# A fourth bank for scores, a modulation in four pieces, moved steps and a last tile in two half-width banks

## The chip, the cores and the metric
The kernel runs as one program on the 8 NeuronCores of one Trainium2 chip. Each pair of cores takes one of four samples, each core half of its 512 tokens; the cores exchange nothing. The time is the device time in microseconds of the slowest core, as a median of several runs.

## The reference, cut to what matters
Two layers of a modulated transformer, all in float32. Layer 0 attends without a mask over 8 heads of 8 columns, layer 1 causally over 32 query heads on 8 key heads of 16 columns; both have a feed-forward part that sums low-rank experts.

```python
mod = (_silu(c) @ wmod).reshape(4, 6, 1, -1)
sa, ca, ga, sb, cb, gb = (mod[:, i] for i in range(6))
ga = (2 * (ga >= 0) - 1) * jnp.maximum(jnp.abs(ga), 0.25)   # gb likewise
h = _layernorm(x) * (1 + ca) + sa
x = x + ga * attention(h)
h = _layernorm(x) * (1 + cb) + sb
x = x + gb * (base(h) + experts(h))       # both layers, one after the other
```

## The kernel before, in words
TensorE, VectorE, ScalarE, GpSimd and the queue of SyncE each run an instruction list written out by hand. PSUM has eight banks, named X0 to X2, K0 to K2, T and A. `job_table` (line 85) gives every use of a bank (a job) its bank and its turn; `free(eng, job)` waits until the job before it in that bank is read, `filled` until TensorE has written it, `drained` until it is read. Moving a job in TensorE's order therefore needs the same move in the table and in the order of its reader.

**Modulation.** The six modulation vectors of a layer are made in pairs: pair n is a sum `ms{n}` over four chunks of 128 rows of `wmod` (`mod_sum`, line 1144). Pair 1 is the gates of layer 0. ScalarE copies it (`mod_rows`, line 619), GpSimd bounds it in four steps (`bounded_gates`, line 504), then `rows_out` (line 365) writes it to DRAM from ScalarE's queue and `rows_to_all` (line 373) reads it back on SyncE's queue, spread over all partitions, into `gate`. GpSimd then multiplies `wo0`, `wbase`, `wB` and the bias by the gates (`gated`, line 520), splits `wbase` and `war` into a high and a low part, and only after that, in its program order, makes the deviations of the second norm (`deviation(1, q)`, line 565). VectorE's `normed(1, 0)` needs that deviation, TensorE's `turned(1, 0)` (line 1456) needs `normed(1, 0)`.

**Attention, both layers.** Scores are made twice. In query-major form (`query_major0/1`, jobs `x0.n`, `x1.n`, banks X) VectorE takes row maxima of them; these are split into two parts and turned by TensorE (`maxima_turned`, jobs `mx`, bank T) and copied by ScalarE into extra rows of the query stack. In key-major form (`key_major0/1`, jobs `e0.u`, `e1.u`, banks K0 to K2 in turn) the product carries the negated maximum with it, and ScalarE takes the exponential (lines 712, 813). `values0/1` (lines 1285, 1592) multiply the exponentials with the values into bank A; ScalarE copies the result, TensorE turns the strips (`strips_turned`, jobs `pk`, line 1601) and VectorE divides (`divided`, at maxima product numbers `DIVIDED1`). The loop over units u runs over 32 key-major products in layer 0 and 48 in layer 1; `ahead0/1` say how many query-major products have been issued by then. `BETWEEN0` and `BETWEEN1` list what else is put behind unit u, in the same order on TensorE and ScalarE: `mx` turned maxima, `ms` and `pm` a modulation pair or a part of it, `pk` strips, `q` a block of queries, `sk` and `sq` key and query stacks, `tr` turned outputs. `ROWS_OUT0` says behind which exponential ScalarE writes pairs 1 and 2 to DRAM. At lines 1552 and 1561 to 1568 the products wait for stacks and for turned maxima.

**After attention 0.** TensorE's order from line 1456 on alternates the turned tiles of the second norm with products of high and low parts (`base_high0`, `base_low0`), the router and expert products (`experts0`), and the turned expert weights (`weighted_turned`, line 1447).

**The last tile.** `y3.1` (lines 1685 to 1697) gathers 512 columns for the last 128 tokens in one bank; VectorE adds them to the residual in two halves (line 1140) and SyncE writes each half out (line 468). Between the products of the end, dummy products (`keep_clock`, line 1175) fill waits.

Of the kernel before, what the change touches and what calls it, by code (L numbers as in the profile page):

```python
# [25 lines left out]
TT = N // P  # L26
# [48 lines left out]
BETWEEN0 = [(3, "pm", 1, 0), (4, "pm", 1, 1), (6, "mx", 2), (9, "ms", 2),  # L75
            (14, "mx", 3), (22, "mx", 4), (23, "pk", 0)]
ROWS_OUT0 = {8: 1, 10: 2}
UNITS1 = KV * len(KM1)

BETWEEN1 = [(0, "q", 2, 0), (1, "mx", 0, 1), (1, "q", 2, 1), (2, "q", 3, 0), (3, "q", 3, 1), (4, "sk", 1, 2), (6, "sq", 2, 0), (8, "mx", 1, 0),  # L80
            (10, "mx", 1, 1), (12, "sq", 2, 1), (14, "sk", 1, 3), (16, "sq", 3, 0), (18, "mx", 2, 0), (20, "sq", 3, 1), (22, "mx", 2, 1),
            (25, "ms", 5), (28, "tr", 0), (30, "mx", 3, 0), (34, "mx", 3, 1), (38, "tr", 1), (45, "tr", 2)]


def job_table():
# [3 lines left out]
    def add(job, bank, reads=1):  # L89
        n, r = jobs.get(bank, 0), reads_done.get(bank, 0)  # L90
        table[job] = (bank, n, r, r + reads)
        jobs[bank], reads_done[bank] = n + 1, r + reads
# [6 lines left out]
    for n in range(STEPS * 2 * TT):  # L99
        add(f"x0.{n}", f"X{n % 3}")  # L100
        add(f"e0.{n}", f"K{n % 3}")
# [24 lines left out]
    for n in range(STEPS * len(QM1)):  # L126
        add(f"x1.{n}", f"X{(n + 1) % 3}", len(QM1[n % len(QM1)][2]))
        add(f"e1.{n}", f"K{n % 3}")
# [16 lines left out]
    add("y3.0", "X1"), add("y3.1", "K0", 2), add("w3", "K1")  # L145
# [10 lines left out]
def ahead1(unit):  # L156
    return min(STEPS * len(QM1), 10 + 4 * (unit + 1), 12 + unit + min(unit // 3, 4))


DIVIDED1 = [n for n in (ahead1(6 * kh + 10) for kh in range(KV)) if n < STEPS * len(QM1)]  # L160
# [6 lines left out]
def build(nc, t):  # L167
    with ExitStack() as ctx:
# [141 lines left out]
        def bank(job):  # L310
            return ps[JOBS[job][0]]
# [40 lines left out]
        def column_parts(u):  # L352

            return [slice(0, D // 2), slice(D // 2, D)] if u == UT - 1 else [slice(0, D)]
# [31 lines left out]
        def _(sp):  # L386
# [77 lines left out]
            for u in range(UT):  # L464
                parts = column_parts(u)
                for i, part in enumerate(parts):
                    drained(sp, f"y3.{u}", len(parts) - 1 - i)
                    sp.dma_start(t["out"][u * P:(u + 1) * P, part], xq[:, u, part]).then_inc(ld["out"], 16)
# [149 lines left out]
        def _(act):  # L618
# [84 lines left out]
            for u in range(UNITS0):  # L703
# [11 lines left out]
                if u < 2:  # L715
# [3 lines left out]
                                      "pm": lambda n, part: mod_rows(n) if part else None})  # L719
# [115 lines left out]
        def _(dve):  # L835
# [300 lines left out]
            for u in range(UT):  # L1136
                dve.wait_ge(s_xb, TT + u + 1)
                filled(dve, f"y3.{u}")
                for part in column_parts(u):
                    dve.tensor_tensor(xq[:, u, part], xq[:, u, part], bank(f"y3.{u}")[:, part], ALU.add).then_inc(drain(f"y3.{u}"), 1)  # L1140

        @block.tensor
        def _(pe):
# [200 lines left out]
            for u in range(UNITS0):  # L1344
# [5 lines left out]
                if u >= 7 and u % 4 == 3:  # L1350
# [4 lines left out]
                                      "pm": lambda n, part: mod_sum(n, (2 * part, 2 * part + 1)),  # L1355
# [115 lines left out]
            experts0(3)  # L1471
            weighted_turned(0)
            base_low0(2)
            low_rank0(0)
            base_high0(3, (0, 1, 2, 3))
# [208 lines left out]
            wide_low(bank("y3.0")[:, :], token_tile(0), h3L, w_hi, False)  # L1684
            free(pe, "y3.1")
            wide_high(bank("y3.1")[:, :], token_tile(1), h3R, w_hi, w_lo, (0, 1))
# [5 lines left out]
            wide_high(bank("y3.1")[:, :], token_tile(1), h3R, w_hi, w_lo, (2, 3))  # L1692
# [3 lines left out]
            pe.matmul(bank("y3.1")[:, :], hwT[:, 1, :], wB[:, :], start=False, stop=False)  # L1696
            wide_low(bank("y3.1")[:, :], token_tile(1), h3L, w_hi, True).then_inc(fill("y3.1"), 1)
# [70 lines left out]
```

## Time and profile before
| what | us |
|---|---|
| median of 3 runs (lowest, highest) | 201.06 (200.07, 201.09) |
| the profiled execution, its own time | 201.28 |
| span of its slowest core, 7 | 199.4 |
| spans of all cores | 197.1 to 199.4 |
| TensorE busy, core 7 | 182.0 |
| VectorE, ScalarE, GpSimd busy, core 7 | 114.2, 94.7, 78.7 |

One execution was recorded; unless a row says otherwise it is core 7's, and times count from the span's start. A line of the timeline gives start, duration, engine, source line, operation, output and inputs by name, shapes and count; a bracket gives the idle time just before it and what ended it. A product's duration has a tail of some 0.16 us that overlaps with the next one, so the pace is read from start to start. In windows, PEclk is the share of 2.4 GHz that TensorE was granted. The first attention stage runs from about 26 to 64 us, the second from 112 to 170 us, the last feed-forward part from 179 us.

### The profile page before, as it was taken

The page shows a single profiled execution, that of the slowest core. Times are in us where ns is not written, and L with a number is a line of the kernel's source. Part 1 is how long each engine was busy: PE and PEld are TensorE (multiplying, and loading weights), DVE is VectorE, ACT ScalarE, POOL GpSimd, SP SyncE. Part 2 cuts the span into 40 slices and gives each one's busy share as a digit, 9 for nine tenths or more (in the row PEclk, how much of TensorE's full clock was granted, in tenths as well). Part 3 has the DMA queues.
Part 4 walks back from the last instruction along what each step waited for, and adds up shares of the span by engine and source line. Part 5 has one row for each costly group of instructions (what it writes and reads, how often), then busy time and mean ns, then how long its engine had stood idle before and what let it go on. Part 6 is the DMA issues. An engine that isn't in the chain of part 4 may idle for free. (4 is left out here: it accounts for less than half of the span.)

```text
span 199.4 us, 3754 instructions; the slowest of 8 cores (197.1 to 199.4 us)
## 1 busy us (share of the span) xinstructions
PE 182.0 (91%) x1378; PEld 124.9 (63%) x1378; DVE 114.2 (57%) x344; ACT 94.7 (47%) x184; POOL 78.7 (39%) x110
## 2 busy tenths in 40 slices
PE   3788999989989989999999899979999989999993
PEld 3646577455544358976598587657666666458871
DVE  0723179795840787589961794866774731155342
ACT  4914187646787243210213664846884767212210
POOL 7520000240699936204420000703999990316000
PEclk9996999999999999999999999999999999999999
DMA  6999699405999993591159400029300300000002
GB/s 146 267 290 324 212 288 322 137 12 120 329 330 209 194 232 124 121 260 40 56 109 274 148 0 0 3 58 217 99 0 2 91 17 3 0 0 3 0 0 105
DMA packets 13907, 25.64 MB, mean 129 GB/s; under 512 B 2029, under 2 KB 5121, under 8 KB 13890
## 3 DMA queue, kind: packets, MB, share of 16 engines
q1 hardware_dynamic: 13578, 25.39, 45.6%
q8 instruction: 11, 0.18, 0.4%
q10 hardware_dynamic: 312, 0.02, 0.1%
q14 instruction: 6, 0.05, 0.1%
HBM read 24.34 MB, written 0.54 MB: 125 GB/s over the span
## 5 line engine op out<-in xcount | busy, mean ns | idle before, releaser
L813 ACT ACTIVATE PR<-K 128x512 f32<-128x512 f32 (+2 forms) x48 | 23.5, 530 | 9.8 <-PE K L1574 9.5
L955 DVE TENSOR_REDUCE mpad<-X 128x1 f32<-128x512 f32 x32 | 20.3, 685 | 4.6 <-PE X L1248 4.5
L1090 DVE CUSTOM_DVE_ANT_0 war<-X,maskq 128x512 f32<-128x512 f32 (+3 forms) x32 | 15.0, 487 | 10.1 <-PE X L1553 10.1
L712 ACT ACTIVATE PR<-K 128x512 f32<-128x512 f32 x32 | 17.7, 601 | 6.3 <-PE K L1266 5.7
L1553 PE MATMUL X<-KS,QS 96*128 96x512 f32 (+2 forms) x48 | 19.2, 426 | 0.5 <-ACT KS L663 0.4
L1572 PE MATMUL K<-QS,KS 128*128 128x512 f32 (+2 forms) x48 | 19.2, 413 | 0.0
L1090 DVE CUSTOM_DVE_ANT_0 wqk<-X,maskq 128x512 f32<-128x512 f32 (+3 forms) x32 | 15.0, 489 | 3.4 <-PE X L1553 3.3
L1266 PE MATMUL K<-QS,KS 128*128 128x512 f32 x32 | 13.2, 442 | 0.6 <-ACT PR L712 0.6
L522 POOL TENSOR_TENSOR wbase<-wbase,gate 128x512 f32<-128x512 f32 x8 | 10.0, 1281 | 8.4 <-DMA gate<-mod_rows 8.4
L658 ACT ACTIVATE QS<-T 32x512 fp32r<-32x512 f32 (+1 forms) x17 | 10.1, 592 | 6.2 <-PE T L1561 3.6
L1248 PE MATMUL X<-KS,QS 96*128 96x512 f32 x32 | 12.2, 411 | 0.1
L1574 PE MATMUL K<-maskk,identb 128*128 128x128 bf16 (+1 forms) x48 | 11.9, 247 | 0.0
L1180 PE MATMUL K<-ident 128*128 128x128 f32 x44 | 8.7, 366 | 3.4 <-POOL mpad L486 3.4
L512 POOL TENSOR_SCALAR otok<-raw 128x256 f32<-128x256 f32 x1 | 1.1, 1097 | 27.2 <-ACT raw L627 27.2
L1180 PEld LDWEIGHTS K<-ident 128*128 128x128 f32 x44 | 7.9, 270 | 4.7 <-POOL mpad L486 3.4
L1592 PE MATMUL A<-PR,vals 128*32 128x256 f32 (+3 forms) x256 | 10.4, 302 | 0.5 <-ACT PR L813 0.3
L512 POOL TENSOR_SCALAR hT<-wv 128x256 f32<-128x256 f32 x1 | 1.1, 1082 | 23.2 <-PE A L1502 23.2
L1572 PEld LDWEIGHTS K<-QS,KS 128*128 128x128 f32 x48 | 9.1, 190 | 1.6 <-issue 0.6
L1592 PEld LDWEIGHTS A<-PR,vals 128*32 128x32 f32 x256 | 7.4, 109 | 4.3 <-DVE otok L977 1.7
L563 POOL TENSOR_TENSOR x<-x,gbias 128x512 f32<-128x512 f32 x4 | 5.2, 1290 | 12.4 <-DVE oT L1030 8.6
L532 POOL TENSOR_TENSOR w_lo<-wbase,w_hi 128x512 fp32r<-128x512 f32 x8 | 10.0, 1280 | 0.0
L1553 PEld LDWEIGHTS X<-KS,QS 96*128 96x128 f32 x48 | 8.9, 197 | 1.6 <-DVE mpad L1090 1.0
(286 smaller groups left out, 434.1 us busy)
## 6 DMA issues: line engine op xcount, KB each, us to landing
wmod<-in_wmod SPq DMA_DIRECT2D x10, 1024.0 KB, 10.9
wmod<-in_wmod SPq DMA_DIRECT2D x4, 512.0 KB, 8.8
wmod<-mod_rows SPq DMA_DIRECT2D x3, 512.0 KB, 5.7
x<-in_x SPq DMA_DIRECT2D x4, 256.0 KB, 3.8
wbase<-in_wbase SPq DMA_DIRECT2D x1, 1024.0 KB, 14.4
gate<-mod_rows SPq DMA_DIRECT2D x2, 512.0 KB, 6.4
wq<-in_wq SPq DMA_DIRECT2D x1, 1024.0 KB, 14.1
wo<-in_wo SPq DMA_DIRECT2D x4, 256.0 KB, 13.5
```

The source lines that it names most:

```text
L658: act.activation(dst, src, ACT.Copy).then_inc(drain(job), 1)
L712: act.activation(pr_slots[:, u % PR_SLOTS, :], bank(f"e0.{u}")[:, :], ACT.Exp).then_inc(drain(f"e0.{u}"), 1)
L813: act.activation(PR[:, kh % 2, o:o + w], bank(f"e1.{u}")[:, 0:w], ACT.Exp, scale=HD1 ** -0.5)\
L955: dve.tensor_reduce(maxima_of(s % 2, 0)[:, qt, k:k + 1], bank(job)[:, :], AX.X, ALU.max).then_inc(drain(job), 1)
L1090: dve.tensor_tensor_reduce(out=junk[n % 2][:, o:o + w], in0=bank(job)[:, o:o + w], in1=maskq[:, N - w:N], scale=1.0, scalar=-BIG, op0=ALU. ...
L1180: pe.matmul(bank(job)[:, 0:P], ident[:, :], ident[:, :], start=True, stop=True)
L1248: pe.matmul(bank(job)[:, :], QS0[0:STACK, h // 2, qt * P:(qt + 1) * P], KS[0:STACK, h, :], start=True, stop=True).then_inc(fill(job), 1)
L1266: pe.matmul(bank(job)[:, :], KS[:, h, kt * P:(kt + 1) * P], QS0[:, h // 2, :], start=True, stop=True)\
L1553: pe.matmul(bank(job)[:, 0:len(ks) * w].rearrange("p (k n) -> p k n", k=len(ks)), QS[0:STACK, g, pr, tq, :], KS[0:STACK, 2 * g + ks[0]:2 * ...
L1572: pe.matmul(dst, KS[:, kh, kt * P:(kt + 1) * P], QS[:, g, pr:pr + n_pr, kt:TT, :], start=True, stop=False)
L1574: pe.matmul(dst[:, :, 0, :], identb[:, :], maskk[:, None, :].to_broadcast([P, n_pr, 2 * OWN]), start=False, stop=True).then_inc(fill(job), 1)
L1592: mm = pe.matmul(dst, vals[:, at:at + STRIP], own, start=(kt == 0), stop=(kt == TT - 1))
```

## The change
- `BETWEEN0`: pair 1 (`pm`) comes in four pieces of one chunk behind units 3, 4, 5 and 6, not in two pieces of two chunks behind 3 and 4; the last piece lies behind the turned maxima of unit 6. Strips of group 0 (`pk`) move from unit 23 to 25.
- `ROWS_OUT0`: ScalarE writes pair 1 behind unit 10 and pair 2 behind 11, not behind 8 and 10.
- `score_bank`: from unit 24 (layer 0) and 36 (layer 1) on, when no query-major product is left, key-major products rotate over K0, K1, K2 and X0.
- `BETWEEN1`: query blocks of groups 2 and 3 move forward, turned maxima, stacks and most later steps one unit back.
- `DIVIDED1`: divisions 0 to 3 come two maxima products earlier.
- Behind the second norm, `base_low0(2)` comes before `weighted_turned(0)`, and `base_high0(3)` is cut in two around `low_rank0(0)`.
- The last tile is gathered in two banks of 256 columns, K0 and K2, each closed by its own low products.

```diff
-BETWEEN0 = [(3, "pm", 1, 0), (4, "pm", 1, 1), (6, "mx", 2), (9, "ms", 2),
-            (14, "mx", 3), (22, "mx", 4), (23, "pk", 0)]
-ROWS_OUT0 = {8: 1, 10: 2}
+BETWEEN0 = [(3, "pm", 1, 0), (4, "pm", 1, 1), (5, "pm", 1, 2), (6, "mx", 2), (6, "pm", 1, 3), (9, "ms", 2),
+            (14, "mx", 3), (22, "mx", 4), (25, "pk", 0)]
+ROWS_OUT0 = {10: 1, 11: 2}
-BETWEEN1 = [(0, "q", 2, 0), (1, "mx", 0, 1), (1, "q", 2, 1), (2, "q", 3, 0), (3, "q", 3, 1), (4, "sk", 1, 2), (6, "sq", 2, 0), (8, "mx", 1, 0),
-            (10, "mx", 1, 1), (12, "sq", 2, 1), (14, "sk", 1, 3), (16, "sq", 3, 0), (18, "mx", 2, 0), (20, "sq", 3, 1), (22, "mx", 2, 1),
-            (25, "ms", 5), (28, "tr", 0), (30, "mx", 3, 0), (34, "mx", 3, 1), (38, "tr", 1), (45, "tr", 2)]
+BETWEEN1 = [(0, "q", 2, 0), (1, "q", 2, 1), (1, "mx", 0, 1), (1, "q", 3, 0), (2, "q", 3, 1), (5, "sk", 1, 2), (7, "sq", 2, 0), (9, "mx", 1, 0),
+            (11, "mx", 1, 1), (13, "sq", 2, 1), (15, "sk", 1, 3), (17, "sq", 3, 0), (19, "mx", 2, 0), (21, "sq", 3, 1), (23, "mx", 2, 1),
+            (25, "ms", 5), (28, "tr", 0), (31, "mx", 3, 0), (34, "mx", 3, 1), (38, "tr", 1), (45, "tr", 2)]
+def score_bank(n, alone):
+    return f"K{n % 3}" if n < alone else ("K0", "K1", "K2", "X0")[(n - alone) % 4]
-        add(f"e0.{n}", f"K{n % 3}")
+    for n in range(STEPS * 2 * TT):
+        add(f"e0.{n}", score_bank(n, 24))
-        add(f"e1.{n}", f"K{n % 3}")
+    for n in range(UNITS1):
+        add(f"e1.{n}", score_bank(n, 36))
-    add("y3.0", "X1"), add("y3.1", "K0", 2), add("w3", "K1")
+    add("y3.0", "X1"), add("y3.1", "K0"), add("y3.2", "K2"), add("w3", "K1")
-DIVIDED1 = [n for n in (ahead1(6 * kh + 10) for kh in range(KV)) if n < STEPS * len(QM1)]
+DIVIDED1 = [n - 2 for n in (ahead1(6 * kh + 10) for kh in range(KV)) if n < STEPS * len(QM1)]
...
             experts0(3)
+            base_low0(2)
             weighted_turned(0)
-            base_low0(2)
+            base_high0(3, (0, 1))
             low_rank0(0)
-            base_high0(3, (0, 1, 2, 3))
+            base_high0(3, (2, 3))
...
-            wide_high(bank("y3.1")[:, :], token_tile(1), h3R, w_hi, w_lo, (0, 1))
+            last = [(bank(f"y3.{1 + i}")[:, 0:HALF], part) for i, part in enumerate(column_parts(1))]
+            def last_high(cs):
+                for c in cs:
+                    for w in (w_hi, w_lo):
+                        for dst, part in last:
+                            pe.matmul(dst, h3R[:, c, token_tile(1)], w[:, c, part], start=(c == 0 and w is w_hi), stop=False)
...
-            pe.matmul(bank("y3.1")[:, :], hwT[:, 1, :], wB[:, :], start=False, stop=False)
-            wide_low(bank("y3.1")[:, :], token_tile(1), h3L, w_hi, True).then_inc(fill("y3.1"), 1)
+            for i, (dst, part) in enumerate(last):
+                pe.matmul(dst, hwT[:, 1, :], wB[:, part], start=False, stop=False)
+                for c in range(CH):
+                    mm = pe.matmul(dst, h3L[:, c, token_tile(1)], w_hi[:, c, part], start=False, stop=(c == CH - 1))
+                mm.then_inc(fill(f"y3.{1 + i}"), 1)
```

## Rows read from the trace of the kernel before
**Rows 1.** The view of the cores: span and mean granted clock of each.
```profile
core 1: 197.1 us, clock 1.000
...
core 7: 199.4 us, clock 0.991
```
**Rows 2.** Timeline, TensorE, units 3 to 6 (start, duration, what, idle before).
```profile
35.03 1.07 PE L1158 MATMUL A<-wmod,silu 128*32 128x256 f32 x16
...
40.64 0.66 PE L1256 MATMUL T<-ident,mpad 128*128 128x128 f32 x4 [0.60 <-DVE mpad L906]
```
**Rows 3.** Timeline, ScalarE, with the DMA issues of its queue (ACTq), 38 to 47 us.
```profile
38.15 0.38 ACT L627 ACTIVATE raw<-A 128x256 f32<-128x256 f32 x1 [0.91 <-PE A L1158]
...
43.48 0.91 ACTq L371 DMA_DIRECT2D mod_rows<-raw  x1
...
46.53 0.60 ACT L712 ACTIVATE PR<-K 128x512 f32<-128x512 f32 x1
```
**Rows 4.** Timeline, GpSimd (POOL), 41 to 70 us.
```profile
41.78 0.73 POOL L518 TENSOR_TENSOR raw<-raw,otok 128x256 f32<-128x256 f32 x1
51.48 1.29 POOL L522 TENSOR_TENSOR wo<-wo,gate 65x512 f32<-65x512 f32 x1 [8.97 <-DMA gate<-mod_rows]
...
69.56 0.18 POOL L496 TENSOR_TENSOR vareps<-mv,epscol 128x1 f32<-128x1 f32 x1
```
**Rows 5.** Timeline, VectorE (DVE) and TensorE, 68 to 72 us.
```profile
68.90 0.18 DVE L848 BATCH_NORM_AGGREGATE mv<-st 128x2 f32<-128x6 f32 x1
...
70.49 0.75 DVE L882 SCALAR_TENSOR_TENSOR PR<-PR,rstd,wmod 128x512 f32<-128x512 f32 x1 [0.55 <-POOL rstd L498]
...
69.76 1.10 PE L1379 MATMUL K<-wo,oT 65*128 65x512 f32 x2
71.38 0.63 PE L1204 MATMUL T<-ident,PR 128*128 128x128 f32 x4 [0.52 <-DVE PR L882]
```
**Rows 6.** Windows, core 0: stretch, length, TensorE busy, granted clock, DMA share, GB/s.
```profile
9.00:11.00 2.00, 0.83 (x8) 0.90 0.97 320
11.00:13.00 2.00, 2.00 (x13) 0.50 0.94 291
13.00:15.00 2.00, 2.00 (x17) 0.75 0.95 267
```
**Rows 7.** Timeline, TensorE, first turned tile: core 0, then core 1.
```profile
10.17 0.55 PE L1193 MATMUL X<-ident,PR 128*128 128x128 f32 x3 [2.03 <-ACT PR L680]
...
9.24 0.55 PE L1193 MATMUL X<-ident,PR 128*128 128x128 f32 x3 [1.10 <-ACT PR L680]
```
**Rows 8.** Timeline, core 1: the gates' write and their first use.
```profile
41.44 0.91 ACTq L371 DMA_DIRECT2D mod_rows<-raw  x1
...
47.56 1.29 POOL L522 TENSOR_TENSOR wo<-wo,gate 65x512 f32<-65x512 f32 x1 [7.09 <-DMA gate<-mod_rows]
```
**Rows 9.** Timeline, TensorE, 87 to 162 us: its waits where steps move.
```profile
87.37 0.44 PE L1447 MATMUL T<-ident,oT 128*128 128x128 f32 x2 [0.32 <-DVE oT L1030]
...
120.89 0.66 PE L1561 MATMUL T<-ident,mpad 128*128 128x128 f32 x4 [0.40 <-DVE mpad L906]
...
127.92 0.36 PE L1208 MATMUL T<-hTR,pick 128*96 128x256 f32 x1 [0.28 <-ACT KS L663]
...
134.10 0.66 PE L1561 MATMUL T<-ident,mpad 128*128 128x128 f32 x4 [1.01 <-DVE mpad L906]
...
148.72 0.48 PE L1553 MATMUL X<-KS,QS 96*128 96x512 f32 x1
149.33 1.29 PE L1592 MATMUL A<-PR,vals 128*32 128x256 f32 x32
...
161.71 1.29 PE L1592 MATMUL A<-PR,vals 128*32 128x256 f32 x32 [0.33 <-ACT PR L813]
```
**Rows 10.** Groups of TensorE in 180 to 200 us, and timeline of VectorE's end.
```profile
L1681 PE MATMUL X<-QS,KS 128*128 128x256 f32 x12 | 1.6, 282 | 0.0
...
196.35 0.75 DVE L1140 TENSOR_TENSOR xq<-xq,K 128x256 f32<-128x256 f32 x2 [1.10 <-PE K L1400]
```

More of the change, by code:

```diff
@@ L464, in _ @@
             for u in range(UT):
-                parts = column_parts(u)
-                for i, part in enumerate(parts):
-                    drained(sp, f"y3.{u}", len(parts) - 1 - i)
+                for i, part in enumerate(column_parts(u)):
+                    drained(sp, f"y3.{u + i}")
                     sp.dma_start(t["out"][u * P:(u + 1) * P, part], xq[:, u, part]).then_inc(ld["out"], 16)
@@ L718, in _ @@
                 between(BETWEEN0, u, {"ms": mod_rows, "mx": maxima0, "pk": lambda g: None,
-                                      "pm": lambda n, part: mod_rows(n) if part else None})
+                                      "pm": lambda n, part: mod_rows(n) if part == CH - 1 else None})
                 if u in ROWS_OUT0:
@@ L1137, in _ @@
                 dve.wait_ge(s_xb, TT + u + 1)
-                filled(dve, f"y3.{u}")
-                for part in column_parts(u):
-                    dve.tensor_tensor(xq[:, u, part], xq[:, u, part], bank(f"y3.{u}")[:, part], ALU.add).then_inc(drain(f"y3.{u}"), 1)
+                for i, part in enumerate(column_parts(u)):
+                    job = f"y3.{u + i}"
+                    filled(dve, job)
+                    dve.tensor_tensor(xq[:, u, part], xq[:, u, part], bank(job)[:, 0:part.stop - part.start], ALU.add)\
+                        .then_inc(drain(job), 1)
         @block.tensor
@@ L1354, in _ @@
                 between(BETWEEN0, u, {"ms": mod_sums, "mx": maxima_turned0,
-                                      "pm": lambda n, part: mod_sum(n, (2 * part, 2 * part + 1)),
+                                      "pm": lambda n, part: mod_sum(n, (part,)),
                                       "pk": strips_turned0})
@@ L1684, in _ @@
             wide_low(bank("y3.0")[:, :], token_tile(0), h3L, w_hi, False)
+            last = [(bank(f"y3.{1 + i}")[:, 0:HALF], part) for i, part in enumerate(column_parts(1))]
[4 more added lines that the diff above has]
+                            pe.matmul(dst, h3R[:, c, token_tile(1)], w[:, c, part], start=(c == 0 and w is w_hi), stop=False)
             free(pe, "y3.1")
-            wide_high(bank("y3.1")[:, :], token_tile(1), h3R, w_hi, w_lo, (0, 1))
+            free(pe, "y3.2")
+            last_high((0, 1))
             free(pe, "w3")
@@ L1691, in _ @@
             mm.then_inc(fill("w3"), 1)
-            wide_high(bank("y3.1")[:, :], token_tile(1), h3R, w_hi, w_lo, (2, 3))
+            last_high((2, 3))
             pe.wait_ge(s_wg, 2 * (CH + 1))
```

## The prediction

> **What bounds the kernel now.** I read the cores first. The time is that of the slowest core. Core 7 ends at 199.4 us with a mean granted clock of 0.991, core 1 at 197.1 us at 1.000 [rows 1]. I take core 7, on which the profiled time of 201.28 us hangs: its span and 1.9 us around it. The median of the three runs, 201.06 us, is 0.2 us lower; the sum below is made against 201.28 us.
>
> On core 7 TensorE is busy nearly throughout, so only its own instructions, its waits and its clock count. Its timeline shows few waits, and for each the question is what it hangs on. Two kinds matter. In both attention stages TensorE stands before turned maxima, stacks and value products [rows 2, 9]. Between them it stands before the first turned tile of the second norm: the product before it starts at 69.76 us and needs 1.10 us with a tail of some 0.2 us, so it is through at 70.6 us; the transpose starts at 71.38 us [rows 5]. That wait is short, but what ends it decides this case.
>
> **The chain that ends it.** Pair 1 of the modulation holds the gates. ScalarE copies its sums at 38.15 us and writes them out at 43.48 us [rows 3]; between lie four GpSimd steps that are done at 41.78 + 0.73 = 42.51 us [rows 4]. So the issue at 43.48 us does not wait for the gates but for its place in ScalarE's order, behind the exponential of unit 8. From there 8.0 us go by until GpSimd has the gates (wo gated from 51.48 us), and it then works without a gap until the deviation of tile 0 at 69.56 us, 18.1 us later [rows 4]. VectorE had the statistics at 68.90 + 0.18 = 69.08 us, so GpSimd is already 0.4 us late; VectorE's second normalising step starts at 70.49 us, TensorE's transpose at 71.38 us [rows 5]. Hence this transpose starts 27.9 us after the gates' write is issued, whatever TensorE does before. Whatever is won in the first attention stage ends in a longer wait there; whatever delays the write is lost in full.
>
> **The change, part by part.** First layer, pair 1 in four pieces. A piece of half the size costs about 0.54 us instead of 1.07 us [rows 2]. Maxima products 12 to 15 reach VectorE 0.5 to 1.0 us sooner. By adding up the starts, the turned maxima of unit 6 move from 40.64 us, where they had waited 0.60 us [rows 2], to about 39.6 us. But the fourth piece of 0.5 us now lies behind them, so what follows is only 0.5 us sooner, and the sums are complete at 40.5 instead of 38.1 us; ScalarE first copies the maxima, then the sums at about 40.6 us, and the gates are bounded 4.4 us later (38.15 to 42.51 us before), at 45.0 us.
>
> The write moves from unit 8 to unit 10. Between these lies pair 2's whole sum, for which ScalarE waits: its exponential of unit 10 starts at 46.53 us [rows 3], 0.5 us less in the new kernel, 46.0 us. **The gates' write goes out at 46.0 us instead of 43.48 us: +2.5 us.** The gates are ready at 45.0 us, so they do not add to it. Bounds: 2.2 us, if unit 10 comes another 0.3 us sooner, and 2.8 us, if nothing of the 0.5 us is won. On SyncE the read back of the gates, pair 3's load and the weights behind it move by the same 2.5 us, the second write follows at once; none of these has a reader before 64 us. GpSimd's 18.1 us of work keep their length, so the transpose starts at 73.9 us.
>
> Fourth score bank in the first layer, and strips of group 0 at unit 25 instead of 23: I estimate that they take away up to 0.8 us of short waits for ScalarE. It does not enter the sum: TensorE arrives at the transpose at 70.6 - 0.5 - 0.8 = 69.3 us and stands until 73.9 us, 4.6 us instead of 0.75 us. Cover for these 1.3 us is that wait; were the gates in time, they would be worth nothing either, as GpSimd's chain ends at the same time.
>
> **The clock.** Core 0 stood 2.03 us before its product at 10.17 us [rows 7]. In the windows around it the granted clock is 0.90, 0.50 and 0.75 [rows 6]: of six microseconds 0.4 + 2.0 + 1.0 = 3.4 us at the lower level of 1.2 GHz, which cost 1.7 us. Core 1 stood 1.10 us at the same place [rows 7] and kept its clock [rows 1]. A wait of 4.6 us is longer than either, so I expect a fall here, and behind it only dense products, which run at half speed until the clock is back: +1.7 us. Bounds: 0, if it holds, and 2.6 us, if the low stretch covers half as much work again. The Trainium skill says the same in "TensorE: Matmul & The Clock Gate", section "What's actually happening": the low clock is the default and activity releases it. By that rule the sum would be the one with the fall.
>
> Second norm and experts: the turned weights of pair 0 move behind one block of low products. Their wait of 0.32 us [rows 9], 0.4 us from start to start, goes, covered by 0.9 us of products; the low-rank product behind it, which waits for ScalarE's copy, gets two high products as cover. -0.4 us, bounds 0 and -0.5 us. What is next late is VectorE's second tile of the next norm, about 0.2 us behind TensorE's new arrival, which is why I go no further.
>
> Second attention stage. (a) A query block of 0.8 us now runs before the second turned maxima: the 0.40 us at 120.89 us [rows 9] go. (b) Stack 2 is made one unit later and the first value products lie between it and the next query stack: the 0.28 us at 127.92 us, 0.4 us from start to start, go. (c) The turned maxima that waited 1.01 us at 134.10 us [rows 9] come a unit later, behind some 0.6 us of products, and the maxima turned two units earlier now stand after two products that VectorE needs, which feeds it 0.35 us sooner: -0.9 us. (d) Divisions two products earlier: the value products start at 149.33 us, 0.61 us behind the start of a maxima product that ends, tail and all, after 0.48 us [rows 9], of which 0.3 us count; -0.3 us. (e) Turned maxima beside value products, the fourth bank: the largest wait in the tail, 0.33 us at 161.71 us, is for ScalarE's exponential [rows 9], not for a bank, so the bank gets little; -0.4 us with the rest of (a), bounds 0 and -0.8 us. Together -0.4 - 0.4 - 0.9 - 0.3 - 0.4 = -2.4 us; query block 3 joined to the others saves one more change between kinds of product, which I take at 0.2 us, the estimate from 120 to 125 us: -2.6 us. Bounds: -1.7 us, if VectorE is next late by what (c) gives, and -3.4 us. ScalarE's and VectorE's queues have room: each moved step keeps its reader a unit or more away.
>
> Last tile in half-width banks. Twelve products of 256 columns take 1.6 us with one tail of 0.28 us [rows 10], 0.12 us each, so 24 of them for 12 of twice the width cost at most 0.1 us more, and two more changes of kind some 0.2 us. TensorE ends 0.3 us later; but the first of VectorE's two additions, together 0.75 us from 196.35 us [rows 10], is then done before, which takes 0.33 us off. Sum 0, bounds -0.2 and +0.2 us.
>
> **Sum.** 201.28 + 2.5 + 1.7 - 0.4 - 2.6 + 0 = 202.5 us; less the 0.2 us between this execution and the median, 202.3 us.
>
> **The rivals.** *Clock holds.* The gates are late, but the clock stays up: 202.3 - 1.7 = 200.6 us. For it: core 1's 1.10 us passed without a fall [rows 1, 7]. Against it: the longer wait of core 0 brought one [rows 6, 7].
>
> *The gates are not late, or GpSimd has slack* (the other side). On core 1 the write goes out at 41.44 us and wo is gated from 47.56 us, 6.1 us later and not 8.0 us [rows 8]. If the slow core's 1.9 us came from a collision of its read with the other cores' loads and the later write escapes it, the shift is 2.5 - 1.9 = 0.6 us, the wait of TensorE about 2.7 us. Then 202.3 - 1.9 = 200.4 us, and 198.7 us without a fall. It decides from a landing under 6.5 us. Against it: the other cores' loads move by the same amount.
>
> *VectorE next late.* With TensorE up to 2.6 us ahead, the maxima in the second attention stage become the wait themselves and (a) to (d) give half: 202.3 + 1.2 = 203.5 us. Against it: by the starts that I added up, only the maxima of unit 11 come within 0.2 us of VectorE.
>
> **How the numbers follow.** Forecast 0.66, clock holds 0.10, gates not late 0.13, VectorE next late 0.11. 0.5% of 201.06 us, 1.0 us, is about what a measurement of this kernel can tell from no change. The forecast, 202.3 us with about 0.8 us of spread, gives 0.41 to slower and 0.25 to no difference; the clock rival 0.07 to no difference and 0.03 to faster; the gates rival 0.05 and 0.08; the last 0.11 to slower. Faster 0.11, same 0.37, slower 0.52. The range reaches down past the first two rivals with a fall, and up to the last with its bounds: 200.0 to 204.0 us.
>
> **What would show it.** The profile of the changed kernel should show the gates' write at about 46.0 us, wo gated from about 54 us, TensorE idle for 3 to 5 us before the first turned tile of the second norm, a granted clock below 1 behind it on the slow cores, and no wait over 0.4 us before turned maxima in the second attention stage. If wo is gated before 52 us, the main step is wrong; if the idle time is there and the clock stays at 1, only the size is.

## The result, and the profile after

| | us |
|---|---|
| after, median of 4 runs (lowest, highest) | 205.01 (204.41, 205.64) |
| before, measured beside it | 201.07 |
| ratio after to before, 95% interval | 1.02 (1.0145 to 1.0255) |
| profiled execution after | 204.41 |
| span of its slowest core, 2 | 202.6 |

The change makes the kernel slower, as forecast, but by 3.9 us and not by 1.2 us: the forecast of 202.3 us and its range, which ended at 204.0 us, were too low. In some executions of any of these kernels all cores of a die run some per cent longer at a lower granted clock; the medians in this document include them, the ratios leave them out.

The view of the cores, after:

```profile
core 0: 200.9 us, clock 0.983
core 1: 200.3 us, clock 0.983
core 2: 202.6 us, clock 0.983
...
core 7: 200.9 us, clock 0.992
```

Before, core 1 stood at 1.000 and core 7 at 0.991 [rows 1]. Now no core is left at 1.000. The place shows in the timelines of core 2, first ScalarE with its DMA issues and GpSimd, then TensorE:

```profile
38.11 0.60 ACT L718 ACTIVATE PR<-K 128x512 f32<-128x512 f32 x1 [0.87 <-PE K L1274]
39.42 0.59 ACT L664 ACTIVATE QS<-T 32x512 fp32r<-32x512 f32 x1 [0.71 <-PE T L1264]
40.04 0.38 ACT L633 ACTIVATE raw<-A 128x256 f32<-128x256 f32 x1
...
45.39 0.60 ACT L718 ACTIVATE PR<-K 128x512 f32<-128x512 f32 x1
45.41 1.05 ACTq L378 DMA_DIRECT2D mod_rows<-raw  x1
```

```profile
43.68 0.74 POOL L524 TENSOR_TENSOR raw<-raw,otok 128x256 f32<-128x256 f32 x1
53.13 1.29 POOL L528 TENSOR_TENSOR wo<-wo,gate 65x512 f32<-65x512 f32 x1 [8.71 <-DMA gate<-mod_rows]
```

```profile
30.44 0.48 PE L1274 MATMUL K<-QS,KS 128*128 128x512 f32 x1
...
67.86 1.10 PE L1387 MATMUL K<-wo,oT 65*128 65x512 f32 x2
72.98 1.09 PE L1212 MATMUL T<-ident,PR 128*128 128x128 f32 x4 [4.03 <-DVE PR L888]
...
78.99 0.82 PE L1212 MATMUL K<-ident,PR 128*128 128x128 f32 x4
...
82.83 0.60 PE L1212 MATMUL T<-ident,PR 128*128 128x128 f32 x4
```

These answer to [rows 3], [rows 4] and [rows 5]. The gates are ready at 43.68 + 0.74 = 44.42 us, their write goes out at 45.41 us, GpSimd gates `wo` from 53.13 us, and TensorE stands for 4.03 us before the first turned tile of the second norm. The bracket names VectorE; VectorE's step itself had stood 4.06 us for GpSimd's `rstd`. On the other cores the wait is 2.97 to 4.33 us. Behind it the clock is down, in the windows of core 2 (busy times of TensorE, its weight loads, VectorE, ScalarE and GpSimd; the column before the last two is the granted clock):

```profile
70.00:72.00 2.00, 0.00 (x0) 0.00 (x0) 0.00 (x0) 0.00 (x0) 1.90 (x3) 1.00 1.10 187
72.00:74.00 2.00, 1.02 (x5) 1.05 (x6) 1.84 (x4) 0.00 (x0) 0.19 (x1) 0.65 1.03 242
74.00:76.00 2.00, 2.00 (x4) 0.83 (x3) 1.71 (x3) 1.09 (x2) 0.56 (x1) 0.50 0.88 325
76.00:78.00 2.00, 2.00 (x6) 1.61 (x5) 1.63 (x4) 0.00 (x0) 1.76 (x3) 0.50 0.43 111
78.00:80.00 2.00, 2.00 (x11) 1.60 (x11) 0.75 (x1) 0.15 (x1) 1.06 (x2) 0.64 0.65 180
```

**Where the 3.1 us between the two spans lie.** Core 7 before, core 2 after, each stretch from start to start of the instructions named:

| stretch | before | after | difference | forecast |
|---|---|---|---|---|
| start to first score product | 31.90 | 30.44 | -1.46 | 0 |
| to the gates' write | 11.58 | 14.97 | +3.39 | +2.5 |
| to `wo` gated | 8.00 | 7.72 | -0.28 | 0 |
| to first turned tile, second norm | 19.90 | 19.85 | -0.05 | 0 |
| to its third | 6.96 | 9.85 | +2.89 | +1.7 |
| to its fourth | 4.54 | 4.54 | 0 | 0 |
| to first turned tile, third norm | 12.89 | 12.45 | -0.44 | -0.4 |
| to its second | 2.30 | 3.05 | +0.75 | 0 |
| to its last | 6.29 | 6.30 | +0.01 | 0 |
| to first turned tile, fourth norm | 75.21 | 74.02 | -1.19 | -2.6 |
| to its second | 5.17 | 5.13 | -0.04 | 0 |
| to the end | 14.69 | 14.23 | -0.46 | 0 |

The sum is +3.1 us, the difference of the unrounded spans (202.55 and 199.43 us). The first line is not the change's: core 7 before had a fall of the clock near its start (0.50 from 17 to 20 us), as core 0 had one earlier [rows 6], and in this execution after no core had one. Without that line the change costs 4.6 us on such a core. From the first score product to the write the cores agree within 0.02 us in both kernels, but for core 6 after (15.69 us), so different cores compare well here. From the write to `wo` gated, the landing, they do not: 6.1 to 8.1 us before, 6.6 to 8.0 us after.

### The profile page after: what moved, and what is told of

Its sections match the earlier page's. It is cut to its first block and busy times, and to the rows that moved or that the text cites. A ratio compares the mean times of both kernels' runs of the same rounds, so it can differ in the third digit from the quotient of the medians.

```text
span 202.6 us, 3783 instructions; the slowest of 8 cores (200.3 to 202.6 us)
## 1 busy us (share of the span) xinstructions
PE 184.0 (91%) x1392; PEld 126.9 (63%) x1392; DVE 114.5 (57%) x344; ACT 93.9 (46%) x184; POOL 78.7 (39%) x110
## 5 line engine op out<-in xcount | busy, mean ns | idle before, releaser
L819 ACT ACTIVATE PR<-K 128x512 f32<-128x512 f32 (+2 forms) x45 | 22.3, 536 | 4.2 <-PE K L1583 3.9
L718 ACT ACTIVATE PR<-K 128x512 f32<-128x512 f32 x30 | 16.6, 600 | 7.4 <-PE K L1274 6.8
L1581 PE MATMUL K<-QS,KS 128*128 128x512 f32 (+2 forms) x45 | 17.7, 407 | 0.0
L1274 PE MATMUL K<-QS,KS 128*128 128x512 f32 x30 | 12.6, 449 | 0.5 <-ACT QS L664 0.4
L1188 PE MATMUL K<-ident 128*128 128x128 f32 x44 | 8.2, 350 | 3.4 <-POOL mpad L492 3.4
L1583 PE MATMUL K<-maskk,identb 128*128 128x128 bf16 (+1 forms) x45 | 11.1, 247 | 0.0
L888 DVE SCALAR_TENSOR_TENSOR PR<-PR,rstd,wmod 128x512 f32<-128x512 f32 x10 | 7.5, 748 | 5.6 <-POOL rstd L504 5.6
L1188 PEld LDWEIGHTS K<-ident 128*128 128x128 f32 x44 | 7.4, 256 | 4.7 <-POOL mpad L492 3.4
L502 POOL TENSOR_TENSOR vareps<-mv,epscol 128x1 f32<-128x1 f32 x14 | 2.7, 192 | 18.5 <-DVE mv L854 18.5
```

What stands on the lines that cost most here:

```text
L718: act.activation(pr_slots[:, u % PR_SLOTS, :], bank(f"e0.{u}")[:, :], ACT.Exp).then_inc(drain(f"e0.{u}"), 1)
L819: act.activation(PR[:, kh % 2, o:o + w], bank(f"e1.{u}")[:, 0:w], ACT.Exp, scale=HD1 ** -0.5)\
L1188: pe.matmul(bank(job)[:, 0:P], ident[:, :], ident[:, :], start=True, stop=True)
L1274: pe.matmul(bank(job)[:, :], KS[:, h, kt * P:(kt + 1) * P], QS0[:, h // 2, :], start=True, stop=True)\
L1581: pe.matmul(dst, KS[:, kh, kt * P:(kt + 1) * P], QS[:, g, pr:pr + n_pr, kt:TT, :], start=True, stop=False)
L1583: pe.matmul(dst[:, :, 0, :], identb[:, :], maskk[:, None, :].to_broadcast([P, n_pr, 2 * OWN]), start=False, stop=True).then_inc(fill(job), 1)
```

## The experiments

Each ratio is to the kernel before on the same chip: 201.52 us beside late write, early gates, clock held and second stage, 201.59 us beside pieces alone, weights order, short chain and combined, 201.88 us beside the others.

**The write alone.** The kernel before with one line changed:

```diff
-ROWS_OUT0 = {8: 1, 10: 2}
+ROWS_OUT0 = {10: 1, 11: 2}
```

> The kernel before with one edit: ScalarE writes pair 1 (the gates) behind unit 10 instead of 8, pair 2 behind 11 instead of 10. If the late write is the cause of the loss: the write 2.5 to 3 us later, TensorE's first turned tile of the second norm as much later, a wait of TensorE of about 3.5 us before it, a lower granted clock behind it on most cores, 4 to 6 us slower than before (ratio 1.02 to 1.03). If GpSimd's chain has slack or the clock holds: the write as late, but 0 to 2.5 us slower.

Measured: 207.24 us, ratio 1.028 (1.0219 to 1.034). This one line alone costs more than the whole change. TensorE's first and second turned tile on the slowest core, 2:

```profile
74.23 1.09 PE L1204 MATMUL T<-ident,PR 128*128 128x128 f32 x4 [3.61 <-DVE PR L882]
79.82 0.38 PE L1204 MATMUL K<-ident,PR 128*128 128x128 f32 x2
```

The write went out at 46.33 us, 14.66 us behind the first score product and not 11.58 us: +3.1 us. From there to the first turned tile 27.90 us passed, the time that passed before. The two turned tiles are 5.59 us apart instead of 3.33 us: +2.3 us for the clock. So 5.4 us are explained by two terms, against 5.7 us between the medians. The time from write to tile is as forecast, and the rival in which the read back lands sooner falls on the slowest core: landing took 8.06 us there. On core 6 it took 5.97 us, the first turned tile came 25.85 us behind the write, and its wait was 1.57 us; so the quicker landing exists, but on a core that does not set the time.

On core 2 itself a second chain arrived together with GpSimd's. VectorE's first normalising step reads the scale and shift of the second norm, pair 2, which go through DRAM too (`wmod<-mod_rows`, behind the weights in SyncE's queue):

```profile
72.53 0.75 DVE L872 SCALAR_TENSOR_TENSOR PR<-X,mv,wmod 128x512 f32<-128x512 f32 x1 [3.70 <-DMA wmod<-mod_rows]
73.33 0.75 DVE L882 SCALAR_TENSOR_TENSOR PR<-PR,rstd,wmod 128x512 f32<-128x512 f32 x1
```

VectorE stood 3.70 us for this read back and then no longer for `rstd`; GpSimd had it ready within 0.1 us of that. The other seven cores show no such wait in this run.

**The four pieces alone.** The kernel before with pair 1 in four pieces, both writes left behind units 8 and 10:

```diff
-BETWEEN0 = [(3, "pm", 1, 0), (4, "pm", 1, 1), (6, "mx", 2), (9, "ms", 2),
+BETWEEN0 = [(3, "pm", 1, 0), (4, "pm", 1, 1), (5, "pm", 1, 2), (6, "mx", 2), (6, "pm", 1, 3), (9, "ms", 2),
...
-                                      "pm": lambda n, part: mod_sum(n, (2 * part, 2 * part + 1)),
+                                      "pm": lambda n, part: mod_sum(n, (part,)),
```

> The kernel before with pair 1 alone in four pieces behind units 3, 4, 5 and 6, and both writes left where they were (behind the exponentials of units 8 and 10). Theory A (the four pieces are what makes the gates late): in the changed kernel the gates were ready 13.97 us behind the first score product, against 10.61 us before, on every core; so ScalarE, which now reaches the write behind unit 8 first, must stand at it for some 2.4 us (write at 14.0 instead of 11.57 us behind the first score product), with the exponentials of units 9 and 10 queued behind it, and the first turned tile comes 2.4 us later on the cores where GpSimd's chain ends it, with a fall of the clock behind: 4 to 5 us slower than before. Theory B (as the prediction had it: pieces of half the size bring what follows 0.5 us sooner, gates ready at 13.1 us): write 1.5 us later, units behind it 0.5 us sooner, 1.5 to 3 us slower. Theory C (the pieces are harmless, the place of the write alone did it): within 0.5 us of before.

Measured: 205.98 us, ratio 1.0239 (1.0174 to 1.0303). ScalarE of core 3:

```profile
43.89 0.60 ACT L712 ACTIVATE PR<-K 128x512 f32<-128x512 f32 x1 [1.30 <-PE K L1266]
46.01 0.91 ACTq L371 DMA_DIRECT2D mod_rows<-raw  x1
46.97 0.60 ACT L712 ACTIVATE PR<-K 128x512 f32<-128x512 f32 x1 [2.48 <-POOL raw L518]
```

ScalarE stood 2.48 us before the next exponential; its queue was held by the write, which waited for GpSimd's last bounding step. The write left 14.0 us behind the first score product on all cores, as theory A said, not at 13.1 us (B) and not unchanged (C). So each of the two edits is enough by itself to make the gates late: the pieces make them ready 3.4 us later (13.98 instead of 10.61 us behind the first score product), which sends them 2.4 us later; the moved write sends them 3.1 us later. Together they cost 3.4 us, not 5.5 us, since the later write covers the later gates. What it costs differs by core: on cores 0, 3, 5 and 6 landing took 7.7 to 8.4 us, TensorE waited 2.3 to 3.0 us and the two turned tiles were 5.7 to 6.0 us apart; on the other four it took 6.1 to 6.4 us, TensorE waited 0.8 to 1.1 us, the clock held, and they ended at 198.1 to 198.7 us.

**Gates early in the changed kernel.** The changed kernel with two pieces and the writes behind units 8 and 10 again, all else kept:

```diff
...
-ROWS_OUT0 = {10: 1, 11: 2}
+ROWS_OUT0 = {8: 1, 10: 2}
...
```

> The changed kernel with pair 1 again in two pieces behind units 3 and 4 and written out behind unit 8 (pair 2 behind 10); all else stays changed. If the late gates are the whole loss: the first turned tile where it was before, no low clock behind it, and the rest of the change shows alone, 1 to 1.5 us faster than before. Rival (the second stage's moves or the experts' order lose by themselves): as slow as before or slower, though the wait is gone.

Measured: 200.97 us, ratio 0.9955 (0.9917 to 0.9994). The whole loss is gone; what is left of the change gains. The write is back at 11.57 us. But TensorE, ahead by what the first stage gained, now stands 1.51 us on the slowest core, 4:

```profile
71.15 0.63 PE L1212 MATMUL T<-ident,PR 128*128 128x128 f32 x4 [1.51 <-DVE PR L888]
75.92 0.60 PE L1212 MATMUL K<-ident,PR 128*128 128x128 f32 x4
```

Its clock fell too (4.77 us between the tiles), as on cores 1 and 3, which waited 1.31 and 1.22 us; cores 0 and 2, which waited 1.06 and 1.00 us, kept it (3.33 us). Gains in the first attention stage that GpSimd does not follow can thus cost more than they bring.

**The clock held.** The changed kernel with 16 of the kernel's own dummy products ahead of the first turned tile (each leaves two records in the trace). They write into the bank that the tile then overwrites: added work that doesn't touch the output.

```diff
+            keep_clock("h1.0", 16)
             turned(1, 0)
```

> The changed kernel with 16 dummy products of 128 columns in the wait before the first turned tile of the second norm. If the fall of the clock costs 2.7 us: granted clock 1.00 from 70 us on, the tile as late as in the changed kernel, the products behind it at full pace, 2 to 3 us faster than the changed kernel, so still 1 to 2 us slower than before. Rival (the clock costs little, the late tile is all): within 1 us of the changed kernel.

Measured: 203.2 us, ratio 1.0088 (1.0053 to 1.0122). TensorE on the slowest core, 2:

```profile
69.26 1.10 PE L1387 MATMUL K<-wo,oT 65*128 65x512 f32 x2
70.19 3.74 PE L1188 MATMUL T<-ident 128*128 128x128 f32 x32
74.62 0.63 PE L1212 MATMUL T<-ident,PR 128*128 128x128 f32 x4 [0.69 <-DVE PR L888]
...
77.95 0.60 PE L1212 MATMUL K<-ident,PR 128*128 128x128 f32 x4
```

The dummy products fill the wait, the tile comes no sooner (27.81 us behind the write), and the two tiles are 3.33 us apart, on all eight cores within 0.02 us. The difference to the changed kernel is the clock's share: 205.0 - 203.2 = 1.8 us by the medians, 1.1% or 2.3 us by the ratios. What stays, +0.9%, is the late tile less what the rest of the change gains. On cores 3, 5 and 6 the dummy products ran past the end of the wait and pushed the tile back themselves, by 0.2 to 0.9 us; on the slowest core they did not. The 2.89 us of the table are the slowest core's; on the eight cores of the changed kernel the tiles are 4.80 to 6.01 us apart.

**GpSimd's chain two microseconds shorter.** The changed kernel, gates as late as there, with one step moved on GpSimd:

```diff
-            gp.wait_ge(s_pad, 1)
-            split_a(0, war[:, :, :])
             gp.wait_ge(s_bg, 1)
...
             deviation(1, 0)
+            gp.wait_ge(s_pad, 1)
+            split_a(0, war[:, :, :])
             deviation(1, 1)
```

> The changed kernel with one move on GpSimd: the split of the router weights (0.67 + 1.43 us) runs behind the deviation of tile 0 of the second norm instead of ahead of it. Nothing on TensorE, VectorE or ScalarE is touched, the gates are as late as in the changed kernel. Theory A (GpSimd's chain from the gates to that deviation ends TensorE's wait): from the first gated weights to the first turned tile 17.8 instead of 19.87 us on every core, TensorE's wait 1.9 instead of 4.0 us, 2.1 us faster than the changed kernel; the clock may still fall behind 1.9 us, so no more than that: about 202.9 us, 201.5 us if it holds. Theory B (VectorE's statistics or something else on that stretch is next late at once, or the wait has another cause): no gain, 205 us.

Measured: 204.45 us (203.74 to 206.88) beside 201.59 us, too spread for a ratio; only the profile decides. GpSimd of core 4, then its first two turned tiles:

```profile
53.13 1.28 POOL L528 TENSOR_TENSOR wo<-wo,gate 65x512 f32<-65x512 f32 x1 [8.90 <-DMA gate<-mod_rows]
...
69.18 0.19 POOL L502 TENSOR_TENSOR vareps<-mv,epscol 128x1 f32<-128x1 f32 x1
69.44 0.56 POOL L504 TENSOR_TENSOR rstd<-vareps,half 128x1 f32<-128x1 f32 x1
69.96 0.67 POOL L558 CAST QS<-war 128x576 fp32r<-128x576 f32 x1
```

```profile
71.31 1.09 PE L1212 MATMUL T<-ident,PR 128*128 128x128 f32 x4 [2.55 <-DVE PR L888]
77.32 0.67 PE L1212 MATMUL K<-ident,PR 128*128 128x128 f32 x4
```

From `wo` gated to the tile 18.18 us, against 19.85 us: 1.7 us sooner, on every core, where theory A said 2.1 us and B nothing. The deviation itself came 2.0 us sooner (53.13 to 69.18 us, 16.05 us instead of 18.02 us); of that 0.3 us went because VectorE's step took 1.06 us and not 0.75 us on the seven cores where it now started beside the split's cast on GpSimd. So GpSimd's program order is shown to have ended TensorE's wait. With it shorter, the read back of pair 2 comes next: seven cores stood 0.25 to 2.81 us for it, and on core 5 it, and not `rstd`, held VectorE to the end:

```profile
69.55 0.75 DVE L878 SCALAR_TENSOR_TENSOR PR<-X,mv,wmod 128x512 f32<-128x512 f32 x1 [2.81 <-DMA wmod<-mod_rows]
```

The 202.9 us of theory A did not come, for two reasons. Seven cores still waited 1.9 to 2.7 us, and on all of them the clock fell, with tiles 4.8 to 6.0 us apart; only core 6, at 1.07 us, was spared, and it ended at 196.4 us. A wait cut by half cost as much clock as the whole one. And on the slowest core, 1, another 1.3 us went between the third and the fourth norm (75.31 instead of 74.0 us), where its die ran at the third clock level of the last section; the profile of the expert order shows the same without this edit.

**The order of the expert steps alone.**

```diff
             experts0(3)
+            base_low0(2)
             weighted_turned(0)
-            base_low0(2)
+            base_high0(3, (0, 1))
             low_rank0(0)
-            base_high0(3, (0, 1, 2, 3))
+            base_high0(3, (2, 3))
```

> The kernel before with only the order of the expert steps changed (low products of tile 2 ahead of the turned weights of pair 0, high products of tile 3 in two halves). Theory A (from the two traces: the first turned tile of the third norm comes 0.44 us sooner, but TensorE then stands 0.92 instead of 0.17 us before the first value block, since ScalarE's router exponential for tiles 2 and 3 is queued behind a copy of turned weights that came later, and VectorE's residuals behind it): 0.3 us slower than before, 201.4 against 201.1 us. Theory B (the prediction's step): 0.4 us faster. They differ by 0.7 us, which five rounds can just tell.

Measured: 201.94 us, ratio 1.003 (1.0 to 1.0061), on the side of theory A; the forecast's -0.4 us (0.998) lies outside. VectorE and TensorE of core 1:

```profile
87.48 0.18 DVE L1014 TENSOR_REDUCE lsum<-lg 128x2 f32<-128x30 f32 x1 [0.96 <-ACT lg L741]
```

```profile
93.97 0.60 PE L1204 MATMUL T<-ident,PR 128*128 128x128 f32 x4
96.08 1.13 PE L1512 MATMUL K<-wv,hT 128*128 128x128 f32 x8 [0.94 <-DVE x L852]
97.04 0.60 PE L1204 MATMUL A<-ident,PR 128*128 128x128 f32 x4
```

The wait before the turned weights is gone, and from the fourth tile of the second norm to the first of the third 12.43 us pass instead of 12.89 us, as forecast. But ScalarE copies the turned weights ahead of the router exponential of tiles 2 and 3, so the exponential comes later too; VectorE waits 0.96 us for it instead of 0.53 us, everything of VectorE behind it is 0.43 us later, and the first value block waits for the residual that frees its bank: 0.94 us instead of 0.17 us. Net +0.3 us.

**The second attention stage, whole and in parts.** The kernel before with the new `BETWEEN1`, the earlier divisions and the fourth bank from unit 36 on; then each of the three alone.

```diff
-BETWEEN1 = [(0, "q", 2, 0), (1, "mx", 0, 1), (1, "q", 2, 1), (2, "q", 3, 0), (3, "q", 3, 1), (4, "sk", 1, 2), (6, "sq", 2, 0), (8, "mx", 1, 0),
+BETWEEN1 = [(0, "q", 2, 0), (1, "q", 2, 1), (1, "mx", 0, 1), (1, "q", 3, 0), (2, "q", 3, 1), (5, "sk", 1, 2), (7, "sq", 2, 0), (9, "mx", 1, 0),
...
-DIVIDED1 = [n for n in (ahead1(6 * kh + 10) for kh in range(KV)) if n < STEPS * len(QM1)]
+DIVIDED1 = [n - 2 for n in (ahead1(6 * kh + 10) for kh in range(KV)) if n < STEPS * len(QM1)]
...
-        add(f"e1.{n}", f"K{n % 3}")
+        add(f"e1.{n}", score_bank(n, 36))
```

> The kernel before with only the second attention stage changed (table of steps, divisions two products earlier, fourth bank from unit 36). By the prediction 2.6 us faster; by the changed kernel's trace, in which score product 0 to score product 38 lasted only 1.2 us less than before, 1.0 to 1.5 us faster; a ratio of 0.993 to 0.995.

> The kernel before with only the new list of steps of the second attention stage (queries, stacks, turned maxima). Read from the last turned tile of the third norm to the first turned tile of the fourth, on a core with an undisturbed clock: 75.2 us before, 74.0 us with all three parts of the second stage. Theory A (the shifted steps bring what there is, divisions and fourth bank nothing): 74.0 us. Theory B (the prediction's terms in proportion: steps -1.9 of -2.6): 74.3 us. Theory C (the steps shift a wait only, the gain is that of the bank or the divisions): 75.0 us or more.

> The kernel before with only divisions 0 to 3 of the second layer two maxima products earlier. Same stretch, 75.2 us before. Theory A (not on the path): 75.2 us. Theory B (the prediction's term): 74.9 us. Theory C (VectorE, which the maxima wait for, is pushed back by each division): 75.4 us or more, and the loss of 0.38 us that the full change showed between units 12 and 24 is theirs.

> The kernel before with only the fourth score bank of the second layer from unit 36 on. Same stretch, 75.2 us before. Theory A (the waits of the tail are for ScalarE's exponentials, which are the pace there, not for a bank): 75.1 to 75.2 us. Theory B (a bank more lets the products run ahead of ScalarE and hides its delays): 74.8 us or less.

Measured: the whole 200.58 us, ratio 0.9942 (0.9914 to 0.9971). The parts have one timed execution each (203.12, 202.06 and 201.19 us), which says nothing at this size; what is read is the stretch from the last turned tile of the third norm to the first of the fourth, which hardly differs between cores (73.80 to 73.84 us on the eight cores with the steps moved):

| kernel | us | against before |
|---|---|---|
| before | 75.2 | |
| steps moved | 73.8 | -1.4 |
| divisions earlier | 75.0 | -0.2 |
| fourth bank | 75.1 | -0.1 |
| all three (also in the changed kernel) | 74.0 | -1.2 |

The parts do not add up: the steps alone are 0.2 us better than all three. TensorE's waits with the steps moved, core 1, all that the timeline marks between 115 and 150 us:

```profile
125.46 0.39 PE L1553 MATMUL X<-KS,QS 96*128 96x256 f32 x1 [0.32 <-DVE mpad L1090]
130.96 0.66 PE L1561 MATMUL T<-ident,mpad 128*128 128x128 f32 x4 [0.17 <-DVE mpad L906]
137.69 0.36 PE L1208 MATMUL T<-hTR,pick 128*96 128x256 f32 x1 [0.25 <-ACT KS L663]
```

Against [rows 9] the waits of 0.40, 0.28 and 1.01 us are 0, 0 and 0.17 us, and one of 0.32 us is new: a maxima product before whose bank VectorE is not done. The third line, 0.25 us, is no gain or loss: before, the same stack was waited for 0.23 us. That makes -1.2 us of the -1.4 us. With all three parts there is one wait more, 0.23 us for ScalarE's exponential, which the fourth bank alone shows too (0.22 us); it is as long as what the three together lack against the steps alone.

**The last tile alone.** The kernel before with `y3.1` in two banks of 256 columns, as in the change.

> The kernel before with only the last tile gathered in two banks of 256 columns. Theory A (from the traces: from the first turned tile of the end's second half to the span's end 14.1 to 14.3 us in the runs with the change's last tile, 14.6 to 14.7 us in those without; TensorE's last products take 1.96 us from start of the last low-rank product either way, and the first of VectorE's two additions now runs beside them): 14.2 instead of 14.6 us on every core, 0.4 us faster, 0.998 of before. Theory B (the prediction's step, 0 +- 0.2 us, since 24 products of half the width cost more than 12): no change. Theory C (the 0.4 us in those traces belong to another part of the change): 14.6 us here.

Measured: 200.66 us, ratio 0.9955 (0.9922 to 0.9988); the interval takes in the 0.4 us of theory A at its edge and leaves out B. From the second turned tile of the fourth norm to the end of the span 14.08 to 14.13 us pass on the eight cores, before 14.60 to 14.75 us. VectorE's end, core 1:

```profile
192.34 0.69 DVE L1147 TENSOR_TENSOR xq<-xq,X 128x512 f32<-128x512 f32 x1 [1.45 <-PE X L1712]
193.24 0.42 DVE L1147 TENSOR_TENSOR xq<-xq,K 128x256 f32<-128x256 f32 x1 [0.21 <-PE K L1716]
194.07 0.42 DVE L1147 TENSOR_TENSOR xq<-xq,K 128x256 f32<-128x256 f32 x1 [0.41 <-PE K L1716]
```

Between the additions lie 0.41 us of idle time, so the first is hidden beside products, and what follows TensorE is one addition of 0.42 us instead of two of together 0.75 us [rows 10]. The slowest core of this profile, 7, is slow for a cause that the edit does not touch: VectorE stood 2.27 us for the read back of pair 2, TensorE 2.17 us before the first turned tile, and the clock fell.

**What helps, put together.** The changed kernel with two pieces and the write behind unit 8, the expert steps as before, and the shorter chain on GpSimd. It keeps the first layer's fourth bank and strips, the second stage and the last tile.

> The changed kernel with pair 1 in two pieces and its write behind unit 8 as before, the expert steps in the order of before, and the split of the router weights behind the first deviation on GpSimd. It keeps the fourth bank, the later strips, the second attention stage and the last tile of the change. Theory A: the run with pieces and write put back stood at 0.9955 of before and still waited 1.0 to 1.5 us before the first turned tile on five cores, three of them with a clock fall; the shorter chain takes that wait away, so the gains of all parts add up: second attention stage -1.2, last tile -0.4, first attention stage -0.8: 2.4 us faster than before, 198.6 us. Theory B (the last two do not reach the end of the kernel): as the second stage alone, 0.994 of before, 199.9 us.

Measured: 199.74 us, ratio 0.9912 (0.9878 to 0.9945), faster than both kernels. On core 3 the wait before the first turned tile is down to 0.50 us:

```profile
67.72 1.10 PE L1387 MATMUL K<-wo,oT 65*128 65x512 f32 x2
69.32 0.63 PE L1212 MATMUL T<-ident,PR 128*128 128x128 f32 x4 [0.50 <-DVE PR L888]
```

On all cores the wait is 0.50 to 0.66 us, and the two tiles are 3.33 us apart: no fall there any more. It gained 1.8 us, not the 2.4 us of theory A, whose ratio (0.988) lies at the edge of the interval; theory B (0.994) lies inside it near the other edge. Both remain possible by the time. The trace speaks for theory A: on the die that kept its clock (cores 4 to 7) 165.0 to 165.2 us pass from the first score product to the end, against 167.2 to 167.6 us on the eight cores before, 2.0 to 2.6 us less; on the other die, the slower one, the third clock level of the last section took 1.3 us of it back.

## Why the forecast had the direction and the main chain right, and the size wrong

- **The chain from the write to the turned tile: right.** 27.9 us before, 27.57 us after, 27.90 us with the write alone, 27.81 us with the clock held, each on the slowest core. Left out was pair 2's read back: the prediction noted that it has no reader before 64 us, but not that VectorE is that reader, at about 67 us, nor when it lands. Before, no core waited for it; in the changed kernel four cores stood 0.6 to 1.9 us for it, and each then stood 2.3 us or more for `rstd`, so it did not add to the time there.
- **TensorE's arrival at the wait: put too early.** Its wait was put at 4.6 us and was 4.03 us. The prediction let TensorE arrive 0.5 + 0.8 us sooner. Counted from the first score product to the start of that wait, it came after 39.0 us before and 38.5 us after: 0.45 us sooner. With the pieces alone it is 39.3 us, 0.3 us later; with two pieces again in the changed kernel 38.2 us. So the 0.8 us for the first layer's fourth bank and the later strips were about right (0.75 us; no run separates the two), and the 0.5 us for the pieces had the wrong sign.
- **The gates' write, +2.5 us: this step failed, it is +3.4 us.** The prediction took 0.5 us off the place of unit 10 because "what follows is only 0.5 us sooner". Counted from the first score product, unit 10's exponential comes 14.95 us behind it after and came 14.63 us before: 0.3 us later, not 0.5 us sooner. The working added up starts on TensorE as if only TensorE set them. The score product of unit 4 starts at 4.20 us after and 4.21 us before, though the piece ahead of it is half as long: it waits for ScalarE's copy of turned maxima (0.44 us of idle time go to that copy on core 0 of the changed kernel, and none before). The turned maxima of unit 6 then come 0.45 us sooner instead of 1.04 us, and the fourth piece behind them costs more than that. The bounds of 2.2 and 2.8 us only asked how much of the 0.5 us is won; that something is lost was left out. The gates, put at 45.0 us, were ready at 31.90 + 13.98 = 45.9 us in the times of before.
- **The clock, +1.7 us: right that it falls, too small.** It was sized from a shorter wait at another place. The slowest core lost 2.9 us, others 1.5 to 2.7 us between the first two tiles. As the slowest of eight sets the time, the worst of the spread was the number to take. The Trainium skill, "TensorE: Matmul & The Clock Gate", section "What's actually happening", has the low clock as the default which activity releases; the run that kept TensorE busy through the wait agrees, with 3.33 us on all cores.
- **Weights order, -0.4 us: the step itself right, its end wrong.** The prediction said that VectorE is next late by about 0.2 us. The first tile did come 0.44 us sooner, but the same move delays VectorE by 0.43 us through ScalarE's queue, which the prediction had not asked: +0.3 us.
- **Second attention stage, -2.6 us: half.** Terms (a) and (b) came, (c) nearly (0.84 of 1.01 us of wait), and 0.32 us of a new wait stand against them. The -0.3 us for the divisions are -0.2 us alone and nothing beside the rest; the -0.4 us of (e) leaned on the 0.33 us wait for ScalarE's exponential, which stays (0.34 us with the steps moved), and the 0.2 us of the joined blocks on no wait at all; the fourth bank gives 0.1 us. The 1.4 us missing are near the +1.2 us of the rival "VectorE next late", but only the one new wait of 0.32 us is of its kind.
- **Last tile, 0 us: it is -0.5 us.** The 0.33 us of the hidden addition was right. The price of 0.3 us on TensorE was not there: from the second turned tile to the first tile's low-rank product 8.7 us pass in both kernels, from there to the end of the last product 2.8 us in both.

Between the two profiles the forecast was +1.2 us and +3.1 us came. Write, clock, second stage and expert order missed by 0.9, 1.2, 1.4 and 0.7 us, all on the side of slower; against them stand only the last tile (0.5 us), the read back (0.3 us) and core 7's slow start before (1.5 us). The range had been made as if such errors would partly cancel.

## What to carry to other kernels

When a step is cut in pieces, ask for each product behind it which engine released it in the trace; only those that waited for the shortened step move, and starts added up on one engine overstate the gain. Of an instruction placed in a queue by unit number, look first at what it feeds: here one DMA issue, two units later, was worth more than the whole change, because the chain behind it had no slack on the slowest core. And where TensorE runs ahead into a wait, count the clock behind it as a price of its own at its worst core, or shorten the chain it waits for before gaining anything ahead of it.

## What the hardware showed besides

A cut of the wait from 4.0 to 2.0 us left the fall behind it as long (tiles 6.0 us apart on core 0 and 1 of the short chain, as on core 2 of the changed kernel). Over the eight cores of all fourteen profiles, TensorE waited 1.22 to 4.33 us before the first turned tile 31 times; the clock fell behind each of these waits, and the first two tiles were 4.5 to 6.0 us apart, without order by the length of the wait. In the other 81 cases the wait was 1.07 us or less and the clock held. These are waits at this one place of this kernel; other places were not compared.

In the profile of the combined kernel all four cores of one die ran at a third level for some 15 us, with TensorE busy throughout, while the other die stayed at 1.00; core 3, then core 4:

```profile
112.00:116.00 4.00, 3.88 (x26) 3.52 (x26) 3.51 (x21) 2.42 (x5) 0.00 (x0) 0.81 0.00 0
116.00:120.00 4.00, 4.00 (x26) 3.46 (x25) 3.55 (x18) 1.88 (x4) 0.00 (x0) 0.81 0.00 0
120.00:124.00 4.00, 4.00 (x29) 3.69 (x29) 0.73 (x4) 1.63 (x3) 0.33 (x1) 0.86 0.00 0
```

```profile
112.00:116.00 4.00, 4.00 (x27) 3.20 (x27) 3.69 (x22) 2.55 (x5) 0.00 (x0) 1.00 0.00 0
```

On core 0 it cost 1.3 us between the third and the fourth norm (75.35 us instead of 74.0 us), and the profiles of the short chain and of the expert order show it on one die too. The Trainium skill, "TensorE: Matmul & The Clock Gate", section "Seeing it yourself", tells of a limiter at 13/16 of the full clock that takes a whole die; the trace agrees on the level and the die. The section has it last as long as the load; here it ended after some 15 us, with TensorE busy for 3.6 to 4.0 of every 4 us before, during and after it. What sets it off here wasn't tried.
